# Two-layer GNN: where in a slot of the first layer the one-hot tiles are turned and copied

**Profile.** The page is one execution under the profiler, slowest core; times in us unless marked ns, Lnnn a source line. Parts: engine busy times, 40 slices in busy tenths (PEclk is TensorE's granted clock), DMA queues, the critical chain, the costliest instruction groups (busy, mean ns, idle before and its releaser), DMA issues. The chain is left out here.

```text
span 1291.6 us, 22240 instructions
## 1 busy us (share of the span) xinstructions
PE 1149.8 (89%) x5219; PEld 881.4 (68%) x5219; DVE 1061.1 (82%) x2575; ACT 886.9 (69%) x2613; POOL 826.3 (64%) x864
## 2 busy tenths in 40 slices
PE   5897999999999999999998775999999999999985
PEld 4665677777777777777774454678777777777763
DVE  5675699999999999999997896677777768776786
ACT  2232698999899989989994485576767767675720
POOL 4005677777777777777760203777777777777775
PEclk9898999999999999999999887999999999999998
DMA  7126677777777777777763012333333333334354
GB/s 206 51 102 175 188 207 214 211 216 211 213 214 213 212 213 214 211 213 213 213 191 123 0 49 90 107 109 110 110 107 110 106 110 109 107 107 111 109 165 120
DMA packets 78766, 195.69 MB, mean 152 GB/s; under 512 B 15690, under 2 KB 34546, under 8 KB 78644
## 3 DMA queue, kind: packets, MB, share of 16 engines
q0 software_dynamic: 54000, 169.58, 47.0%
q1 hardware_dynamic: 21134, 21.50, 5.5%
q10 hardware_dynamic: 3510, 3.20, 0.7%
HBM read 180.98 MB, written 13.24 MB: 150 GB/s over the span
## 5 line engine op out<-in xcount | busy, mean ns | idle before, releaser
L734 POOL DMA_INDIRECT ring<-qv_tab,v_src x440 | 428.5, 974 | 216.4 <-issue 87.7
L1468 POOL DMA_INDIRECT y_ring<-y_tab,e_idx x381 | 373.0, 979 | 191.2 <-issue 78.3
L795 ACT ACTIVATE ring<-ring 128x65 f32<-128x65 f32 x1720 | 431.7, 335 | 0.0
L1567 PE MATMUL bank<-y_ring,hot 128*128 x880 | 244.8, 399 | 47.3 <-SPq L1491 28.7
L1617 DVE SCALAR_TENSOR_TENSOR kx<-bank,rdeg,kx 128x256 f32 x440 | 212.6, 483 | 85.6 <-PE bank L1567 76.0
L854 PE MATMUL bank<-kx,hotT 128*128 x880 | 235.4, 392 | 39.1 <-ACT hotT L752 37.8
L1548 PE MATMUL bank<-y_parts,src_hot 128*128 128x512 f32 x875 | 267.5, 436 | 0.0
L868 PE MATMUL bank<-ring,hot 128*128 128x265 f32 x880 | 259.9, 394 | 2.9 <-DVE acc L1050 2.4
L1502 ACT ACTIVATE src_hot<-src_off,piece_id 128x640 fp32r<-128x640 f32 x175 | 144.8, 828 | 135.2 <-DVE src_off L1584 85.0
L1567 PEld LDWEIGHTS bank<-y_ring,hot 128*128 128x128 f32 x880 | 163.4, 194 | 101.3 <-issue 73.0
L854 PEld LDWEIGHTS bank<-kx,hotT 128*128 128x128 f32 x880 | 160.8, 191 | 94.6 <-issue 73.6
(11 more groups left out here) (269 smaller groups left out, 969.9 us busy)
## 6 DMA issues: line engine op xcount, KB each, us to landing
ring<-qv_tab,v_src POOLq DMA_INDIRECT x440, 3.8
qv_tab<-qv_out SPq DMA_DIRECT2D x25, 264.0 KB, 2.0
y_ring<-y_tab,e_idx POOLq DMA_INDIRECT x381, 2.8
y_tab<-acc SPq DMA_DIRECT2D x12, 256.0 KB, 2.6
out_dram<-kx ACTq DMA_DIRECT2D x24, 128.0 KB
xs<-in_x_dram SPq DMA_DIRECT2D x4, 640.0 KB, 13.4
kx<-in_x_dram SPq DMA_DIRECT2D x4, 640.0 KB
src_i<-in_src_dram SPq DMA_DIRECT2D x35, 64.0 KB, 3.0
```

The source lines that it names most:

```text
L734: pool.indirect_dma_start(one_step(r, 0, PITCH), None, qv_tab, bass.IndirectOffsetOnAxis(ap=v_src[:, r:r + 1], axis=0)).then_inc(got[r % R ...
L795: A.activation(part, part, ACT.Copy, scale=one_step(r, EX + h, EX + h + 1)).then_inc(scaled, 1)
L1468: pool.indirect_dma_start(y_ring[:, e % RH, :], None, y_tab, bass.IndirectOffsetOnAxis(ap=e_idx[:, e:e + 1], axis=0)).then_inc(y_got[e % R ...
L1567: T_.matmul(bank[r % SB][:, 0:D], hot[:, r % HR, :], y_ring[:, bass.ds(places[r % LOADED], 1), :], start=True, stop=True).then_inc(sums_do ...
```

**Old kernel.**

| | kernel before |
|---|---|
| median of runs | 1295.51 us |
| the profiled execution's own time | 1293.58 us |
| its span in the profile | 1291.6 us |
| mean granted TensorE clock | 0.972 of full |
| TensorE busy | 1149.8 us (89%) |
| VectorE busy | 1061.1 us (82%) |
| ScalarE busy | 886.9 us (69%) |
| GpSimd busy | 826.3 us (64%) |
| gathers of the first layer (L734) | 440, from 105.5 to 671.2 us |
| gathers per 50 us, in 200 to 600 us | 39 or 40 |

**Task.**

```python
h = jnp.maximum(_layernorm(x, axis=-1), 0.0)
q = (h @ Wq.T + bq).reshape(n, H, D)
k = (h @ Wk.T + bk).reshape(n, H, D)
v = (h @ Wv.T + bv).reshape(n, H, D)
e = jnp.einsum('ehd,ehd->eh', q[src], k[dst]) * scale
m = jax.ops.segment_max(e, dst, num_segments=n)
ex = jnp.exp(e - m[dst])
denom = jax.ops.segment_sum(ex, dst, num_segments=n)
sa = ex / denom[dst]
agg = jax.ops.segment_sum(sa[:, :, None] * v[src], dst, num_segments=n)
...
x = x + first_layer
h = jnp.maximum(_layernorm(x, axis=-1), 0.0)
msg = h[src] * edge_weight1
agg = jax.ops.segment_sum(msg, dst, num_segments=n)
deg = jax.ops.segment_sum(ones, dst, num_segments=n)
x = x + concatenate([agg / maximum(deg, 1), h]) @ W.T + b
```

**Patch.** In TensorE's slot the turning of the next group's one-hots moves from behind the second sum to the front, ahead of the first sum and of turn_rows. On ScalarE the copy of the turned tiles stands behind one scaling in every slot; before, it stood behind one scaling in the first slot of a chunk and behind two in the other four. The instructions and their number are the same.

```diff
@@ scalar
                         if v % PER == 0:
                             exponentials(v // PER)
                         scale_v(v, 0)
-                        if v % PER > 0:
-                            scale_v(v, 1)
                     if g + 1 < GR:
                         copy_hot(g + 1)
                     if v >= 0:
-                        if v % PER == 0:
-                            scale_v(v, 1)
-                            if v > 0:
-                                fade_of(v // PER)
+                        scale_v(v, 1)
+                        if v % PER == 0 and v > 0:
+                            fade_of(v // PER)
                         if v < SHARED:
                             scale_v(v, 2)
@@ tensor
                     if v == 0:
                         pe.wait_ge(keys_kept, NT - KEYS_AHEAD)
+                    if g + 1 < GR:
+                        turn_hot(g + 1)
                     if v >= 0:
                         sum_v(v, 0)
                     if chunk_begins:
                         turn_rows(g // PER - 1)
                     if v >= 0:
                         sum_v(v, 1)
-                    if g + 1 < GR:
-                        turn_hot(g + 1)
                     if chunk_begins:
                         carry_back(g // PER - 1)
```

**Effect.** The kernel needs nearly the same time, 0.47% more.

The change made the kernel slower: 1301.31 us (median of 10 runs, 1298.67 to 1303.9) against 1295.34 us for the kernel before in the same comparison (10 runs, 1292.77 to 1297.59). The ratio is 1.0047, with a 95% interval of 1.0035 to 1.006. The forecast was 1292.5 us.

What follows compares the result with a forecast made beforehand. GpSimd's gathers were taken to bound the kernel, their floor swallowing most of up to 9 us of slack. With 1 to 2 us back in the gathers and 1 to 2 at the drain, -3 us gave 1292.5 us, range 1287 to 1298.

Steps and rivals of the forecast that it cites:

- The gathers bound the layer, at about 1.264 us each: GpSimd's gathers, 200 to 600 us: floor 397 us for 314 against 400 measured; a faster loop wins at most about 3 us.
- the term that hung on it: In the gathers: of up to 9 us of slack for the loop, some 1 to 2 us come back.
- The waits between turning and copy go, and neither sets the pace: Nearly all of TensorE's 27.5 us and ScalarE's 36.7 us of waiting goes, but VectorE is the nearly full engine.
- The 0.5 us of lost waiting a slot: TensorE's slot: about 0.5 us of lost waiting to give back, so that it can run ahead, with three sum banks.
- TensorE runs ahead, so the row products come up to 0.4 us earlier behind scan_back: At each chunk's start: no later, perhaps 0.4 us earlier; over 22 chunks up to 9 us of slack for the loop.
- A loop that runs ahead ends sooner at the drain, 1 to 2 us: At the drain: a loop that runs ahead ends sooner, 1 to 2 us back.
- The way to the other side: TensorE can't run ahead, row products 0.6 us later in 22 chunks, about 1306 us; slower by over 0.2% had chance 0.15.

**Why the prediction was wrong.**

The change made the kernel 6 us slower (1301.3 against 1295.3 us, ratio 1.0047, 1.0035 to 1.006), where 3 us faster was forecast. The main cause is TensorE's clock at the two ends of the layer. The change lets TensorE run ahead, so that it has less to do while it waits for the last chunk, and its granted clock then falls from full to the lower of its two levels. With 16 turnings that nothing reads put into that wait alone, the clock stayed at full, the drain went from 34.2 us to 31.7, and the kernel took 1297.9 us: by added work, 3.4 of the 6 us came back by the medians, 3.0 by the ratios (1.0024, 1.001 to 1.0038). With 4 more such turnings at the fill it took 1297.9 us as well, with a ratio of 1.0014 (1.0001 to 1.0026). The same turnings in the kernel before gave nothing that can be told from no change (ratio 0.999, 0.9975 to 1.0004).

The words below: the fill goes from the first gather to the first one that had to wait for a sum, the stream from there to the last gather, the drain from the last gather to the last accumulation. In each chunk TensorE takes up VectorE's masked scores, VectorE's last scan over them is scan_back, the row products are TensorE's small products behind it (turn_rows), and the shifted scores are the scores less their maximum. Times of stretches come from one profiled execution of each kernel.

- **The gathers bound the layer, at about 1.264 us each.** Right as to what sets the pace: the stream, 403 gathers from start to start, took 516.1 us before and 517.0 after, 1.28 us each. Wrong in the term that hung on it: 1 to 2 us were to come back in the gathers, and the stream was 0.9 us longer.
- **The waits between turning and copy go, and neither sets the pace.** Right in the main: TensorE's 27.5 us of waiting for the copy vanished and ScalarE's wait for the turning fell from 36.7 to 16.1 us, while new waits took the place, 15.6 us of TensorE's for VectorE and 22.6 us of ScalarE's for the shifted scores. The 0.5 us of lost waiting a slot that the forecast gave TensorE were ScalarE's (36.7 / 78 = 0.47); TensorE had 27.5 / 78 = 0.35.
- **TensorE runs ahead, so the row products come up to 0.4 us earlier behind scan_back.** Wrong. In the timeline of the kernel after, at a chunk's start, scan_back (L992) ends at 425.83, and the products (L885) begin 0.45 us behind it, against 0.41 before. The last line is of the view of waits in 200 to 600 us: us in total, times, longest.

```profile
425.30 0.60 PE L833 MATMUL bank<-ident,hot 128*128 128x128 f32 x4
425.42 0.41 DVE L992 TENSOR_TENSOR_SCAN both<-cuts,fwd 80x128 f32<-80x128 f32 x1
425.73 0.61 PE L865 MATMUL bank<-ring,hot 128*128 128x265 f32 x2
...
426.28 0.30 PE L885 MATMUL bank<-ends_to,fwd 80*1 80x84 f32 x2
...
PEld bank L880 <- DVE masked_s L980: 6.4, 15, 0.6
```

  Just ahead of it TensorE has to wait for VectorE's masked scores of that chunk, 0.43 us in each of the 15 chunks, a wait that the same view of the kernel before does not show. So the lead it had is gone there, and the turning (L833) and a sum (L865) stand in the 0.5 us that follow. VectorE's wait for the products was 0.75 us a chunk after, 0.67 before. The forecast took a lead of a free-running loop across a place where the two engines meet.
- **A loop that runs ahead ends sooner at the drain, 1 to 2 us.** This is the step that failed. It did arrive ahead: the masked scores of the last chunk came 6.7 us behind the last gather instead of 7.2. But the end waits for the last gathers' data, TensorE waited 2.98 us instead of 1.37, and its clock fell to 0.63 and 0.50 of full in the next 10 us. The chain from the masked scores to the shifted ones took 7.85 us instead of 5.72; with the wait filled it took 5.72 again. The drain was 1.9 us longer, not 1 to 2 us shorter. With the clock kept it was 31.7 and 31.5 us against 32.3, so the lead itself was worth about 0.7 us, and the forecast put the clock at nothing.
- **Nothing was forecast for the fill.** It became 2.1 us longer. From the masked scores of the first chunk to the first gather that a sum released, it took 14.3 us before and 16.5 after; with the clock kept by four idle turnings it took 15.3. So about 1.2 us are the clock (eight spreading matmuls that took 1.99 us took 3.35) and 0.9 the order: the turning now stands ahead of the row products and of the first sum, and the shifted scores came 9.5 us behind the masked ones instead of 9.1.
- **The way to the other side** was row products 0.6 us later in each of 22 chunks, 1306 us (22 times 0.6 is 13.2 us, which gives 1308.7 with the 1295.5 of before). The sign came true by another mechanism: the products came 0.04 us later. With the turning put back behind the row products in the first slot of each chunk the kernel got slower still, 1309.2 us; that this is near the number named is luck, as the time went into longer gathers.

What stays open: the profiles differ by 4.6 us, the medians by 6.0 (the profiled execution after, 1298.2 us, is the fastest of its kernel), and with both ends filled the kernel is still about 2 us above before (ratio 1.0014, 1.0001 to 1.0026). About one microsecond of it is the order in the fill; the second layer's part varied from 588 to 592 us between the profiled runs without a reason that was tried. How much the fill's clock costs in the median can't be told from the runs, only from the profiles.

**What to carry to other kernels.**

Where one engine's fixed stream is the floor, a lead won by the others was worth nothing in the stream here and moved into waiting at the end: look at what TensorE's granted clock does there before counting a lead as time. If a short serial chain follows a wait of TensorE, work that nobody reads inside the wait can pay, here about 3 us for 16 turnings; where the clock had not fallen, the same turnings gave nothing. And a lead doesn't cross a place where two engines wait for each other; count it only up to the next such place.

**What the runs showed of the hardware.**

A gather's duration goes with what VectorE does when it starts. Nearly all take 0.96 us; 21 of 392 between 160 and 660 us took over 1.0 us before the change, and 36 of 385 in the kernel with the turning put back behind the row products at each chunk's start, whose gathers took 10 us more in sum. VectorE's build of the one-hots, a comparison of two SBUF operands of 0.68 us, runs at some time during 20 of those 21 long ones and 35 of those 36, and during 85 of the 371 others and 95 of the 349 others. It matters where the two meet. In the kernel before, a gather took 1.45 us when it started less than 0.1 us into a build (2 gathers), 1.26 us at 0.2 to 0.3 us into it (10), 1.11 us at 0.4 to 0.5 us (4) and 0.96 us at 0.5 to 0.6 us (2), and 0.96 us when the build began 0.2 us or more behind it (79): a gather that starts under a build is longer by what the build still has to run, less about 0.1 us. In the kernel with the turning put back 32 gathers started within 0.1 us of a build's start, on either side, and took 1.35 us in the mean, from 0.95 to 1.61. The timeline of the kernel before, GpSimd and VectorE:

```profile
416.78 0.96 POOL L734 DMA_INDIRECT ring<-qv_tab,v_src  x1 [0.30 <-issue]
416.85 0.68 DVE L969 TENSOR_TENSOR ring<-ring,bank 128x512 f32<-128x512 f32 x1
...
417.79 0.69 DVE L960 TENSOR_TENSOR hot<-iota_f,v_loc 128x512 f32<-128x512 f32 x1
418.04 1.26 POOL L734 DMA_INDIRECT ring<-qv_tab,v_src  x1 [0.30 <-PE bank L868]
```

and of the kernel with the turning put back:

```profile
226.95 1.56 POOL L734 DMA_INDIRECT ring<-qv_tab,v_src  x1 [0.30 <-issue]
227.00 0.67 DVE L959 TENSOR_TENSOR hot<-iota_f,v_loc 128x512 f32<-128x512 f32 x1
```

The gather that starts with a multiplication of which one operand is in PSUM (L969) keeps its 0.96 us; those that start under or with the build (L960, L959) take 1.26 and 1.56. The Trainium skill, "SBUF — State Buffer", section "Who interferes with whom", says that a VectorE instruction with two SBUF inputs contends with a GpSimd instruction that reads SBUF, by the read interface that they share. The traces agree, 1.56 against 0.96 us; no run moved the build alone to prove it. So what the gathers take beyond the floor of 1.264 us each, 1.28 us in the stream before and 1.31 us with the turning put back, goes with the phase in which VectorE's builds fall, and a change of order on TensorE alone moved it here.
